# Mixture of experts on one core: a rebuilt, unrolled schedule, four units weighted at the output of layer 3

**Trace summary.** One profiled execution on the slowest core, in us unless ns is written; L12 is line 12 of the kernel. 1 busy time (PEld: TensorE's weight loads), 2 busy tenths in 40 slices (PEclk: granted clock), 3 DMA queues, 4 the chain that ended last, 5 costly groups with the idle time before them and its releaser, 6 DMA issues.

```text
span 107.9 us, 1550 instructions
## 1 busy us (share of the span) xinstructions
PE 101.0 (94%) x430; PEld 79.8 (74%) x430; DVE 83.7 (78%) x125; ACT 71.8 (67%) x124; POOL 26.4 (24%) x41
## 2 busy tenths in 40 slices
PE   6998995996799999999999999999999999999990
PEld 2287774884478888888888888888888888888870
DVE  0299999879968979797887978787787878795930
ACT  4359913999059286969695969686869686852350
POOL 5119897978999000000000000000000000000000
PEclk9996799999959999999999999999999999999999
DMA  2984410198500182037104700560006000000006
GB/s 70 311 281 161 150 44 0 49 272 307 200 6 6 33 285 71 0 77 254 58 0 132 228 29 0 146 233 11 0 0 190 5 0 0 0 0 6 0 22 173
DMA packets 6716, 10.28 MB, mean 95 GB/s; under 512 B 1736, under 2 KB 4256, under 8 KB 6712
## 3 DMA queue, kind: packets, MB, share of 16 engines
q1 hardware_dynamic: 6568, 10.10, 29.5%
q10 hardware_dynamic: 144, 0.13, 0.4%
HBM read 9.67 MB, written 0.56 MB: 95 GB/s over the span
## 4 chain that ended last, share of the span: by engine, by line
PE 71%; DMA 10%; DVE 10%; issue 2%; SPq 2%; ACT 2%; DVEq 0%
PE ps L639 17%; PE ps L638 17%; PE ps L640 17%; PE acc L638 6%; PE acc L640 6%; PE acc L639 6%; DMA cw_all<-cw_dram 5%; DMA x_tok<-x 4%; DMA cw_dram<-cw_rows 2%; PE ps L709 2%; DVE h_lo L529 2%; DVE h_lo L503 1%; DVE key L573 1%; DVE rest L577 1%; DVE first L575 1%
## 5 line engine op out<-in xcount | busy, mean ns | idle before, releaser
L415 ACT ACTIVATE h_hi<-z 128x512 fp32r<-128x512 f32 x32 | 20.1, 632 | 20.7 <-DVE z L523 20.7
L529 DVE SCALAR_TENSOR_TENSOR h_lo<-z,h_hi 128x1024 fp32r<-128x1024 f32 (+1 forms) x20 | 22.2, 1119 | 10.7 <-ACT h_hi L415 10.5
L638 PE MATMUL ps<-h_hi,w_hi 128*128 128x512 f32 x64 | 25.4, 398 | 0.0
L639 PE MATMUL ps<-h_lo,w_hi 128*128 128x512 f32 x64 | 25.3, 395 | 0.0
L640 PE MATMUL ps<-h_hi,w_lo 128*128 128x512 f32 x64 | 25.2, 394 | 0.0
L523 DVE SCALAR_TENSOR_TENSOR z<-ps,bias,cw_all 128x512 f32<-128x512 f32 x30 | 22.3, 745 | 1.8 <-PE ps L640 1.4
L503 DVE TENSOR_TENSOR h_lo<-h,h_hi 128x512 fp32r<-128x512 f32 x30 | 22.0, 733 | 1.9 <-ACT h_hi L407 1.9
L404 ACT ACTIVATE h<-ps,bias 128x512 f32<-128x512 f32 x31 | 21.2, 685 | 1.9 <-PE ps L640 1.9
L407 ACT ACTIVATE h_hi<-ps,bias 128x512 fp32r<-128x512 f32 x31 | 21.3, 689 | 0.0
L639 PEld LDWEIGHTS ps<-h_lo,w_hi 128*128 128x128 f32 x64 | 12.3, 192 | 2.9
L638 PEld LDWEIGHTS ps<-h_hi,w_hi 128*128 128x128 f32 x64 | 12.3, 193 | 2.8
(11 more groups left out here) (99 smaller groups left out, 91.6 us busy)
## 6 DMA issues: line engine op xcount, KB each, us to landing
w_raw<-weights SPq DMA_DIRECT2D x7, 512.0 KB, 3.5
cw_all<-cw_dram SPq DMA_DIRECT2D x7, 512.0 KB, 4.4
xT<-x_t SPq DMA_DIRECT2D x2, 256.0 KB, 3.7
x_tok<-x SPq DMA_DIRECT2D x2, 256.0 KB, 4.3
cw_all<-cw_dram SPq DMA_DIRECT2D x2, 256.0 KB, 3.6
out<-out_sb SPq DMA_DIRECT2D x4, 128.0 KB, 2.0
w_raw<-weights SPq DMA_DIRECT2D x1, 256.0 KB, 4.3
w_raw<-weights ACTq DMA_DIRECT2D x1, 128.0 KB, 3.1
```

The costliest lines, as they stand in the source:

```text
L415: fn(h2_hi[b][:, m, :], z2[:, m, :], ACT.Relu).then_inc(h2_hi_done, 1)
L529: stt(h2_lo[b][:, m:m + n, :], z2[:, m:m + n, :], 0.0, h2_hi[b][:, m:m + n, :].bitcast(F32), ALU.max, ALU.subtract).then_inc(h2_lo_done, n)
L638: mm(out_ps, hi_w, hi_x, start=start, stop=False)
L639: mm(out_ps, hi_w, lo_x, start=False, stop=False)
```

**Old kernel.**

| what | value |
| --- | --- |
| median of 3 runs | 110.25 us (110.01 to 110.30) |
| span of the profiled execution | 107.9 us |
| PE busy | 101.0 us, 94% of the span |
| DVE, ACT, POOL busy | 83.7, 71.8, 26.4 us |
| mean granted TensorE clock | 0.968 of full speed |
| instructions | 1550 |

**Reference program.**

```python
gate = (rms_w * x * rsqrt(mean(x * x) + 1e-6)) @ wg_W + wg_b + (cond @ gg_W + gg_b)
p = softmax(gate)                      # 8 experts
cw = p kept at its two largest, 0 elsewhere
h1 = relu(x @ W1[e] + b1[e])           # 128 -> 256
h2 = relu(h1 @ W2[e] + b2[e])          # 256 -> 256
moe = sum over e of cw[e] * (h2 @ W3[e] + b3[e])
x1 = x + moe
out = x1 + rotate(x1)                  # matmul with mix = I + rotation
```

**Modification.** The loops are unrolled and the order of all queues is new:

- Experts 0 and 1 (units 0 to 3) leave layer 2 unweighted: ScalarE writes relu twice (z2 in float32, h2_hi), VectorE subtracts. Their layer 3 output is copied out of the accumulator by ScalarE, and VectorE weights and adds it to x later: eight extra 128x512 products and sums, one after each of steps 6 to 13.
- GpSimd has no 512-column product any more; those go to VectorE. It computes the reciprocal root of both rows in one operation.
- Each expert has a cw tile of its own; raw weights have four buffers (two before), split weights three; biases come in two loads.
- x row 1 and the first columns of the weights come over ScalarE's queue, all else over SyncE's. x_hi of row 0 is made by VectorE.
- The hi and lo parts of cw for the b3 term are split in 64 rows and sent through DRAM, where the whole 128x1024 tile was split before.
- The transpose of cw writes into acc[0], after unit 0 is copied out.

```diff
+PLAIN = 2
+RAW, SPLIT = 4, 3
...
+        cw_all = [sb(f"cw_all{e}", [P, T * P]) for e in range(E)]
...
             sp.dma_start(xT[:, 0, :], x_t[:, 0, :]).then_inc(x_in[0], 16)
             sp.dma_start(sm[:, :], small).then_inc(small_in, 16)
+            sp.dma_start(w_raw[0][:, M:W_HALF], weights[0, :, M:W_HALF]).then_inc(w0_in[1], 16)
+            sp.dma_start(bias[:, 0, :], biases[0]).then_inc(bias0_in, 16)
+            sp.dma_start(w_raw[0][:, W_HALF:], weights[0, :, W_HALF:]).then_inc(w0_in[2], 16)
             sp.dma_start(x_tok[:, 0:TB, :], tokens[:, 0:TB, :]).then_inc(x_tok_in[0], 16)
             sp.dma_start(x_tok[:, TB:T, :], tokens[:, TB:T, :]).then_inc(x_tok_in[1], 16)
...
-            tt(w_lo[0][:, W_HALF:], w_raw[0][:, W_HALF:], w_hi[0][:, W_HALF:].bitcast(F32), ALU.subtract).then_inc(w_lo_pool_done, 1)
-            pool.wait_ge(w_hi_done, 3)
-            tt(w_lo[1][:, 0:W_HALF], w_raw[1][:, 0:W_HALF], w_hi[1][:, 0:W_HALF].bitcast(F32), ALU.subtract).then_inc(w_lo_pool_done, 1)
-            for c in range(MC):
-                pool.wait_ge(h1_act, 2 * (MC + c + 1))
-                tt(h1_lo[1][:, c, :], h1[:, c, :], h1_hi[1][:, c, :].bitcast(F32), ALU.subtract).then_inc(h1_lo_1_done, 1)
...
+            def layer2_out_plain(u, m):
+                e, b = divmod(u, B)
+                act.wait_ge(l2_done, chunk_count(u, m))
+                if u >= 2:
+                    act.wait_ge(h2_lo_done, chunk_count(u - 2, m))
+                b2 = bias[:, e, MC + m:MC + m + 1]
+                fn(z2[b][:, m, :], ps2[b][m][:, :], ACT.Relu, bias=b2).then_inc(plain_act, 1)
+                if u >= 2:
                     act.wait_ge(l3_done, u - 1)
+                fn(h2_hi[b][:, m, :], ps2[b][m][:, :], ACT.Relu, bias=b2).then_inc(plain_act, 1)
...
+            def keep_plain(u):
+                act.wait_ge(l3_done, u + 1)
+                fn(plain[u][:, :], acc[u % B][:, :], ACT.Copy).then_inc(plain_out, 1)
...
+            for u in range(PLAIN_U, UNITS):
+                if u + 2 < UNITS:
+                    weight_hi(u // 2 + 1, u % 2)
+                if u < PLAIN_U + 2:
+                    keep_plain(u - 2)
+                if u + 1 < UNITS:
+                    layer1_out(u + 1, 1)
+                for m in range(MC):
+                    layer2_out(u, m)
+                if u + 2 < UNITS:
+                    layer1_out(u + 2, 0)
...
+            for u in range(PLAIN_U, UNITS):
+                if u + 2 < UNITS:
+                    weight_lo(u // 2 + 1, 2 if u % 2 else 3)
+                layer2_scale(u, 0)
+                if u + 1 < UNITS:
+                    layer1_low(u + 1, 1)
+                layer2_scale(u, 1)
+                layer2_low(u)
+                if u + 2 < UNITS:
+                    layer1_low(u + 2, 0)
+                if 6 <= u < 14:
+                    what, e, b = extra[u - 6]
+                    what(e, b)
...
+            layer2_by_input(0)
+            layer1(2)
+            layer2_by_input(1)
+            layer3(0)
+            layer1(3)
+            layer2(2)
+            pe.wait_ge(route, 2)
+            layer3(1)
+            pe.wait_ge(plain_out, 1)
             pe.wait_ge(cw_done, 1)
             nc.tensor.transpose(cwT_ps, cw[:, :, :].rearrange("p e t -> p (e t)"), ident).then_inc(cwT_done, 1)
-            layer2(0, 1)
-            pe.wait_ge(cw_rows_done, 1)
-            layer3(0, 0)
-            layer1(0, 3)
-            layer2(0, 2)
-            pe.wait_ge(unit0_out, 1)
-            layer3(0, 1)
-            with pe.Fori(0, LOOPS) as k:
-                for s in range(3, 7):
-                    layer1(k, s + 1)
-                    layer2(k, s)
-                    layer3(k, s - 1)
+            for u in range(3, UNITS):
+                if u + 1 < UNITS:
+                    layer1(u + 1)
+                layer2(u)
+                if u == 3:
+                    pe.wait_ge(cw_rows_done, 2)
+                if u - 3 < PLAIN_U:
+                    pe.wait_ge(plain_out, u - 2)
...
+                layer3(u - 1)
```

More of the change, by code:

```diff
@@ L69, in moe_rotate @@
     cw_dram = nc.dram_tensor("cw_dram", [E, T * P], F32, kind="Internal").ap()
+    part_dram = [nc.dram_tensor(f"cw_part{i}_dram", [E, T * P], F32, kind="Internal").ap() for i in range(2)]
     ctx = ExitStack()
@@ L170, in moe_rotate @@
         x_tok_in = [sem(f"x_tok_in{b}") for b in range(B)]
-        w1_0_in = sem("w1_0_in")
-        w2_0_in = sem("w2_0_in")
-        cw_half_in = sem("cw_half_in")
+        w0_in = [sem(f"w0_in{i}") for i in range(3)]
         small_in = sem("small_in")
@@ L215, in moe_rotate @@
         l3_done = sem("l3_done")
-        unit0_out = sem("unit0_out")
-        unit0_weighted = sem("unit0_weighted")
-        base_done = sem("base_done")
+        plain_out = sem("plain_out")
+        base_step = [sem(f"base_step{b}") for b in range(B)]
         mix_done = sem("mix_done")
@@ L222, in moe_rotate, with split_count, raw_count, chunk_count @@
         out_ready = sem("out_ready")
-        dve_order = sem("dve_order")
         pool_order = sem("pool_order")
         tokens = x.rearrange("b (t p) h -> p (b t) h", p=P)
+        PLAIN_U = B * PLAIN
         block = ctx.enter_context(nc.Block())
-        LOOPS = 3
-        def unit(k, s):
-            return 4 * k + s, 2 * k + s // 2, (s // 2) % 2, s % 2
+        def split_count(e, part):
+            return part + 1 if e == 0 else 3 + 2 * (e - 1) + (2 if part == 2 else 1)
+        def raw_count(e):
+            return 16 * (e // RAW if e % RAW == 0 else e // RAW + 1)
+        def chunk_count(u, c):
+            return MC * u + c + 1
         @block.sync
@@ L280, in _ @@
[L280 to L288, removed]
+            load_scales(PLAIN)
@@ new lines, in _ @@
+            load_scales(PLAIN + 1)
+            load_weights(5)
+            load_scales(PLAIN + 2)
+            for e in range(PLAIN):
+                load_scales(e)
+            sp.wait_ge(part_split, 2)
+            for part, rows in zip(part_dram, (cw_rows_hi, cw_rows_lo)):
+                sp.dma_start(part.rearrange("e (t p) -> (e t) p", p=P), rows[:, :].bitcast(F32)).then_inc(part_out, 16)
+            load_weights(6)
+            load_scales(PLAIN + 3)
+            sp.wait_ge(part_out, 32)
@@ L289, in _ @@
+            sp.wait_ge(parts_zeroed, 1)
+            for row, part in zip(STACK, (part_dram[0], part_dram[0], part_dram[1])):
+                sp.dma_start(cw_parts[row:row + E, :].bitcast(F32), part).then_inc(part_in, 16)
+            load_weights(7)
+            for e in range(PLAIN + 4, E):
+                load_scales(e)
             for b in range(B):
@@ L374, in _, with weight_hi @@
             fn = nc.scalar.activation
-            def split_hi(k, s, half):
-                _, e, i, _ = unit(k, s)
+            def weight_hi(e, half):
                 cols = slice(half * W_HALF, (half + 1) * W_HALF)
-                act.wait_ge(raw_in[i], 16 * (k + s // 4 + 1))
-                if half == 0 and s >= 4:
-                    act.wait_ge(l2_done, MC * B * (e - 1))
-                if half == 1 and s >= 2:
-                    act.wait_ge(l1_done, MC * B * e + 1)
-                fn(w_hi[i][:, cols], w_raw[i][:, cols], ACT.Copy).then_inc(w_hi_done, 1)
@@ L409, in layer2_out @@
-            def layer2_out(k, s, m):
-                u, e, i, b = unit(k, s)
-                act.wait_ge(z2_done, MC * u + m + 1)
-                if s >= 2 and m == 0:
-                    act.wait_ge(l3_done, u - 1)
-                fn(h2_hi[b][:, m, :], z2[:, m, :], ACT.Relu).then_inc(h2_hi_done, 1)
-            def step(k, s):
-                split = not (isinstance(k, int) and 4 * k + s + 2 >= UNITS)
-                if split:
-                    split_hi(k, (s // 2 + 1) * 2, s % 2)
-                if not (isinstance(k, int) and 4 * k + s + 1 >= UNITS):
-                    layer1_out(k, s + 1, range(1, MC))
-                for m in range(MC):
-                    layer2_out(k, s, m)
-                if not (isinstance(k, int) and 4 * k + s + 2 >= UNITS):
-                    layer1_out(k, s + 2, range(0, 1))
@@ new lines, in weight_hi, with layer1_out @@
+                if e >= SPLIT and half == 0:
+                    act.wait_ge(l2_done, chunk_count(2 * (e - SPLIT) + 1, 1))
+                elif e >= SPLIT:
+                    act.wait_ge(l3_done, 2 * (e - SPLIT) + 2)
+                fn(w_hi[i][:, cols], w_raw[e % RAW][:, cols], ACT.Copy).then_inc(w_hi_done, 1)
+            def layer1_out(u, c):
+                e, b = divmod(u, B)
+                ps = ps_unit1 if u == 1 else ps1
+                if u == 0:
+                    act.wait_ge(bias0_in, 16)
+                elif u == 2:
+                    act.wait_ge(bias_in, 16)
+                act.wait_ge(l1_done, chunk_count(u, c))
+                if u >= 2:
+                    act.wait_ge(h1_lo_done, chunk_count(u - 2, c))
+                fn(h1[b][:, c, :], ps[c][:, :], ACT.Relu, bias=bias[:, e, c:c + 1]).then_inc(h1_act, 1)
```

(167 more changed lines are left out.)

424 lines of the change are left out of this document (170 added, 254 removed).

**Outcome.** The kernel now needs 3.9% less time.

The changed kernel takes 106.05 us (median of 4 runs, 105.67 to 107.06) where the kernel before takes 110.13 us (109.87 to 110.30): 0.961 of its time, 95% interval 0.954 to 0.969 (the medians alone give 0.963). The profiled execution took 105.86 us, its span is 104.1 us, the mean granted clock 1.00.

The account below looks back on a forecast made before the run. TensorE was taken to set the time wherever it is fed. From 110.25 us, less 4.8 and 0.5, plus 1.0, came about 106, leaned to 105.4 us because the clock should stay up; range 103 to 109.

Parts of the forecast that it names:

- holes in the first 33 us: TensorE's five early 3 us stretches hold 21 matmuls too few, lost to the slow clock and waits: about 4.8 us.
- 0.5 us at the start: Kernel start: early weight loads and x on a second queue may give another 0.5 us.
- new waits behind ScalarE: Around units 3 to 6: ScalarE needs 5.9 us per plain unit against TensorE's 5.5; waits of about 1 us total.
- the gain lies in the first 33 us: TensorE is busy throughout from 60 to 90 us, its product matmuls unchanged, so gain comes only from the first 33 us.
- the waits were for the routing result's trip through DRAM: TensorE's waits of 24 to 30 us: for the routing result and its DRAM trip; they and the clock fall should go.
- what the plain units were to take off the path: Layer 2 scaling: with four plain units no scale is wanted before unit 4's layer 2, so routing waits should go.
- VectorE's added operations shrink its wait for ScalarE, at little cost: Eight later VectorE steps gain a product of about 0.69 us; the lag shrinks the 0.8 us wait, at little cost.
- The prediction's own sum of 6.0 us a step: VectorE's step with an added product comes to 6.0 us if its 0.8 us wait for ScalarE stays.

Follow-up runs that it names:

- run 46: Not a follow-up run: the words say that the changed kernel has executed 46 product matmuls by 17.6 us, the kernel before 30.

**Why the prediction was right in its number, and where its steps missed.**

The prediction was 105.4 us in a range of 103 to 109; 106.05 us was measured. Its sum was 4.8 us from holes in the first 33 us, 0.5 us at the start, less 1.0 us of new waits behind ScalarE. The number held by luck, because two misses cancel: 1.6 us more was won by 33 us than forecast, and about 2 us more was lost behind it.

- **That the gain lies in the first 33 us: right, and larger.** TensorE ran no faster from 60 to 90 us. The changed kernel is 16 matmuls (3.7 us) ahead at 17.6 us and 30 matmuls (6.9 us) at 33.2 us. The 4.8 us forecast for it were counted from five 3 us stretches alone, and the 0.5 us for the start was a guess: with the gate's matmuls done, the kernel before starts its 7th product matmul at 9.16 us and the changed one its 13th at 9.74 us, a lead of about 0.8 us (6 x 0.229 - 0.58).
- **That the waits were for the routing result's trip through DRAM: wrong, and this is the step that failed.** With the first scales loaded early from other data, so that the first four units did not wait for that trip, the kernel before took 109.75 us in place of 109.78; VectorE's listed wait for the scales had been 0.38 us. TensorE waited for VectorE: 1.16 us at 17.58 us for the routing result itself, then 0.87 and 0.66 us for low parts of layer 2. The main cause of the gain is that VectorE no longer keeps TensorE waiting in the first 33 us: these 2.7 us of waits became 0.37 us, the stretch at clock 0.52 behind them is gone (so is one of 0.50 at 9 to 12 us), and TensorE is 6.9 us ahead by 33 us. Two things had made VectorE late.
- **The first, GpSimd's large products beside VectorE, was not in the prediction.** With unit 0's weighting (two GpSimd operations) left out the kernel before took 108.29 us; with GpSimd's four early products moved to VectorE as well, 106.39 us. That is 3.2 us below the 109.61 us measured beside it, with the old loops, buffers and order of units kept. In the trace three small routing operations took 1.31, 0.97 and 1.23 us beside GpSimd's products and 0.22 to 0.23 us without them, and a pair of 128x512 low parts 3.47 us in place of 1.29. TensorE's clock of 0.52 from 30 to 33 us followed the two waits for that pair; without GpSimd's two operations there the waits were gone and the clock stayed at 1.00. The Trainium skill, in SBUF — State Buffer, section "Who interferes with whom", says that a VectorE instruction with two SBUF inputs contends with a GpSimd instruction that reads SBUF, and that whichever comes second is blocked until the first ends. The traces agree: the slow VectorE operation that began at 14.56 us ended at 15.79, and GpSimd's product at 15.70; a scaled product with one input in PSUM, begun at 30.78 us beside a GpSimd subtraction of 30.40 to 31.99 us, kept its 0.74 us.
- **The second, the routing chain ahead of layer 2's outputs, was what the plain units were to take off the path: right in kind.** With the top-two selection left out and GpSimd's early products kept, the old schedule took 105.87 us, which shows that the chain stood on the path there. In the changed kernel cw comes at 23.9 us, 6.4 us later than before, and costs TensorE 0.37 us. At 17.6 us the changed kernel has run 46 product matmuls, the old schedule without GpSimd's large early operations 33 and the kernel before 30; at 60 us it is 228, 213 and 199. So GpSimd's operations are worth, in the old order, 14 of the 29 matmuls of lead (3.2 us), and 15 (3.4 us) come only with the new order. No run separates what that order holds: the plain units, the earlier loads, the second queue, the buffers. Nor was the new order run with GpSimd's products left in it, so the 3.2 us is what they cost in the old order; in the new one, where the routing is wanted later, they might have cost less. In the end times the part of the order is about 2.0 us, 106.39 us against the 104.42 us of the changed kernel with its eight added operations left out, which itself still waits 1.0 us ahead of its last layer 3; with intervals of 0.6 to 0.8 us to each side this split is rough.
- **That ScalarE falls behind and opens 1 us of waits around units 3 to 6: wrong.** ScalarE was full (3.00 us busy in each 3 us window from 21 to 33 us), but TensorE ran 12 to 14 matmuls in each, and its one listed wait there, 0.37 us, was for cw from VectorE. Whatever ScalarE fell behind stayed hidden.
- **That VectorE's added operations shrink its wait for ScalarE, at little cost: wrong in the cost.** They filled a second wait in the step, of 0.28 us as listed, but the larger one stayed at 0.78 us, the step grew from 5.50 us, TensorE's own, to 5.73 us, and with the eight operations left out the kernel took 104.42 us: they cost about 1.6 us. The prediction's own sum of 6.0 us a step, which it set aside, was nearer in kind and 0.3 us too large.
- **Not seen at all:** the last two units now make the low part of layer 2 in one operation of 1024 columns, where there had been two of 512. Undoing that, with the eight operations on GpSimd, took 104.46 to 103.16 us.

The ledger: 110.1, less 6.9 by 33 us, plus 1.6 for the eight operations and 1.3 for the wide last low part, makes 106.1; measured 106.05. The last term was measured with the eight on GpSimd.

**What to carry to other kernels.**

Look at the same instruction's duration in different stretches: a 64-column VectorE operation that takes 1.2 us in one place and 0.22 us in another was held up here, and what runs beside it on GpSimd is the first thing to look for, before any wait further down is put down to a DMA. Work for GpSimd is not free, but here it was cheaper where it overlapped a standing wait of VectorE (the step grew by 0.08 us, with the same operation on VectorE by 0.23); it was dear where VectorE's chain set the pace. An operation added to an engine that waits inside its step does not fill every wait: of 0.60 us, 0.37 went into one wait, and the 0.78 us ahead of the wide low part stayed. In the last units the wide operation was better cut in two, so that the consumer could start on the first half (104.46 to 103.16 us).

**What the hardware showed that was not expected.**

- VectorE operations with two SBUF inputs beside a GpSimd product: 64 columns 1.31, 0.97 and 1.23 us against 0.22 to 0.23; a pair of 512 columns 3.47 us against 1.29. A product with one of its two tile inputs in PSUM: 0.74 us in both cases.
- A GpSimd product or sum of 128x512 took 1.28 to 1.30 us when the eight added operations of the changed kernel were put on GpSimd; in the kernel before three took as long and three 1.61 to 1.65 us.
- The clock of the kernel before at 9 to 12 us was 0.50 in one profile and 1.00 in that of the kernel with early scales, with the same compute code up to there, and the two kernels took the same time (109.78 and 109.75 us): both then waited for cw, made at 17.5 and 17.6 us. Why the clock fell in one and not in the other stays open.
